# Reordering the TensorE and ScalarE streams of a slot-pipelined Fourier-attention kernel

## What was changed

No operation is added, removed or resized; the order of the streams changes.

- PE: in a slot, `nB` is filled before `dC`; both halves of `attend` stood in every even slot, one ahead of `dC` and one ahead of `nC`; now one half stands in each slot, behind all fills, and starts one slot earlier in the count (`u - 5` for `u - 6`). The side work of place 1 moves behind the `nA` fill.
- ACT: for head `i`, the near reciprocal moves ahead of the sine of `nB` (same slot, `2i+2`); the first part of the bowl moves ahead of `nB` (slot `2i+3`); line and the second part of the bowl move from slot `2i+4` into slot `2i+3`, behind `nA` and `nC`; the two squares move from slot `2i+5` to the end of slot `2i+4`.
- POOL: `quotient` is as before (fold of `den`, fold of `num`, side work, the score products of the head before, then the scaled folds); only the last head's score products are issued one tick earlier.
- Two of the side steps on PE and two on ACT (`keep_turned` and `turn_batch` for `o` and `ffn`) move by one place within their slot.

```diff
--- before.py
+++ after.py
@@ -475,7 +475,7 @@
             for t in range(NTICK):
                 if 0 <= t - 1 < NPAIR:
                     share_out(t - 1)
-                if t == 3:
+                if t == 2:
                     score(NHEAD - 1)
                 if 2 <= t < NSLOT - NUNIT:
                     side(NUNIT + t)
@@ -597,11 +597,11 @@
                         second_piece(ahead, 0)
                 behind, at = u // UB - 1, (u % UB, place)
                 if 0 <= behind < B:
-                    if at == (7, 4):
+                    if at == (7, 3):
                         keep_turned("o", behind)
                     if at in ((11, 1), (11, 3)):
                         normalise("ffn", behind, place // 2)
-                    if at == (13, 4):
+                    if at == (13, 3):
                         keep_turned("ffn", behind)
                 if 1 <= behind <= B:
                     if at == (0, 3):
@@ -710,26 +710,26 @@
                     first_num(u + 1)
                 if u % 2 == 1 and 0 <= u - 7 < 2 * NHEAD:
                     copy_av((u - 7) // 2)
-                if u % 2 == 0 and 0 <= u - 4 < 2 * NHEAD:
-                    make_line((u - 4) // 2)
-                    make_bowl((u - 4) // 2, 1)
-                side(u, 1)
+                if u % 2 == 1 and 0 <= u - 3 < 2 * NHEAD:
+                    make_bowl((u - 3) // 2, 0)
+                if u % 2 == 0 and 0 <= u - 2 < 2 * NHEAD:
+                    near_reciprocal((u - 2) // 2)
                 if this:
                     sines(u, "nB")
-                if u % 2 == 0 and 0 <= u - 2 < 2 * NHEAD:
-                    near_reciprocal((u - 2) // 2)
-                if u % 2 == 1 and 0 <= u - 5 < 2 * NHEAD:
-                    first_square((u - 5) // 2)
-                if u % 2 == 1 and 0 <= u - 3 < 2 * NHEAD:
-                    make_bowl((u - 3) // 2, 0)
+                side(u, 1)
                 side(u, 2)
                 if nxt:
                     sines(u + 1, "nA")
+                if u % 2 == 1 and 0 <= u - 3 < 2 * NHEAD:
+                    make_line((u - 3) // 2)
                 side(u, 3)
                 if this:
                     sines(u, "nC")
-                if u % 2 == 1 and 0 <= u - 5 < 2 * NHEAD:
-                    second_square((u - 5) // 2)
+                if u % 2 == 1 and 0 <= u - 3 < 2 * NHEAD:
+                    make_bowl((u - 3) // 2, 1)
+                if u % 2 == 0 and 0 <= u - 4 < 2 * NHEAD:
+                    first_square((u - 4) // 2)
+                    second_square((u - 4) // 2)
                 side(u, 4)
 
             def exponentials(p, e):
@@ -1283,11 +1283,11 @@
                         project_v(ahead)
                 behind, at = u // UB - 1, (u % UB, place)
                 if 0 <= behind < B:
-                    if at == (7, 2):
+                    if at == (7, 1):
                         turn_batch("o", behind)
                     if at[0] == 8:
                         project_o(behind, place - 1)
-                    if at == (13, 2):
+                    if at == (13, 1):
                         turn_batch("ffn", behind)
                     if at == (14, 2):
                         gate(behind)
@@ -1364,7 +1364,6 @@
 
             def slot(u):
                 this, nxt = 0 <= u < NUNIT, 0 <= u + 1 < NUNIT
-                serves = u % 2 == 0 and 0 <= u - 6 < 2 * NHEAD
                 if this:
                     fill(u, "dB", taken["nB"], u)
                 if nxt:
@@ -1373,19 +1372,17 @@
                     fill(u + 1, "d0", taken["nA"], u + 1)
                     fill(u + 1, "n0", taken["nC"], u)
                     fill(u + 1, "dA", act_done["d0"], u + 2)
-                if serves:
-                    attend((u - 6) // 2, 0)
+                if this:
+                    fill(u, "nB", taken["dB"], u + 1)
+                    fill(u, "dC", *((act_done["n0"], u + 2) if nxt else (taken["nC"], u)))
+                if nxt:
+                    fill(u + 1, "nA", taken["dA"], u + 2)
                 side(u, 1)
                 if this:
-                    fill(u, "dC", *((act_done["n0"], u + 2) if nxt else (taken["nC"], u)))
-                    fill(u, "nB", taken["dB"], u + 1)
-                if nxt:
-                    fill(u + 1, "nA", taken["dA"], u + 2)
-                if serves:
-                    attend((u - 6) // 2, 1)
+                    fill(u, "nC", taken["dC"], u + 1)
+                if 0 <= u - 5 < 2 * NHEAD:
+                    attend((u - 5) // 2, (u - 5) % 2)
                 side(u, 2)
-                if this:
-                    fill(u, "nC", taken["dC"], u + 1)
 
             def logits(p):
 
```

## The computation

```python
diff = q[:, :, :, None, :] - k[:, :, None, :, :]
near0 = jnp.abs(diff) < 1e-08
safe = jnp.where(near0, jnp.float32(1.0), diff)
s = jnp.where(near0, R, jnp.sin(R * safe) / safe)
score = jnp.prod(s, axis=-1)
a4 = score ** 4
attn = a4 / (jnp.sum(a4, axis=-1, keepdims=True) + EPS)
out = jnp.einsum('bhqk,bhkd->bhqd', attn, v)
```

## Where the time went without the edit

| | |
|---|---|
| time, median of 3 | 1489.06 us (1488.77 to 1489.09) |
| the profiled execution | 1487.53 us, span 1485.8 us |
| ACT busy | 1122.6 us (76%) |
| DVE busy | 1114.0 us (75%) |
| POOL busy | 1097.8 us (74%) |
| PE busy | 1053.7 us (71%) |
| granted TensorE clock | 1.0 |

### One profiled run, no edit

The page is one execution under the profiler, slowest core; times in us unless marked ns, Lnnn a source line. Parts: engine busy times, 40 slices in busy tenths (PEclk is TensorE's granted clock), DMA queues, the critical chain, the costliest instruction groups (busy, mean ns, idle before and its releaser), DMA issues.

```text
span 1485.8 us, 17375 instructions
## 1 busy us (share of the span) xinstructions
PE 1053.7 (71%) x4820; PEld 513.1 (35%) x4820; DVE 1114.0 (75%) x1432; ACT 1122.6 (76%) x1691; POOL 1097.8 (74%) x864
## 2 busy tenths in 40 slices
PE   4566766666676667666766676656776699999998
PEld 3112322222232223222322232212222466666666
DVE  0788889888978897888878887988888566664343
ACT  2688889888888888888888888888878666554332
POOL 3389798988888898889888988898878956442000
PEclk9999999999999999999999999999999999999999
DMA  2300000000000000000000000000000000000000
GB/s 69 99 9 27 10 6 19 18 8 6 24 13 9 7 25 12 8 6 21 12 8 8 23 12 7 10 22 9 6 6 1 2 2 3 2 1 2 8 8 15
DMA packets 29078, 20.80 MB, mean 14 GB/s; under 512 B 6572, under 2 KB 25622, under 8 KB 28982
## 3 DMA queue, kind: packets, MB, share of 16 engines
q1 hardware_dynamic: 28406, 19.43, 4.6%
q10 hardware_dynamic: 576, 0.26, 0.1%
HBM read 12.33 MB, written 7.34 MB: 13 GB/s over the span
## 4 chain that ended last, share of the span: by engine, by line
PE 37%; ACT 27%; issue 20%; DVE 14%; POOL 2%; SPq 1%; DMA 0%; DVEq 0%; ACTq 0%; POOLq 0%
DVE num L974 11%; PE pair L1348 11%; ACT pair L663 11%; PE pair L1510 4%; PE pair L1498 4%; ACT num L657 3%; ACT eight L669 3%; ACT score L692 3%; PE pair L1190 3%; PE pair L1360 2%; PE pair L1445 2%; PE pair L1320 2%; PE pair L1404 2%; PE pair L1418 2%; DVE den L981 2%
## 5 line engine op out<-in xcount | busy, mean ns | idle before, releaser
L1348 PE MATMUL pair<-q_op,k_op 10*128 10x512 bf16 x2048 | 517.1, 603 | 396.4 <-DVE num L974 313.8
L974 DVE SCALAR_TENSOR_TENSOR num<-pair,num 128x1024 f32<-128x1024 f32 x384 | 460.7, 1219 | 123.9 <-ACT pair L663 121.5
L981 DVE SCALAR_TENSOR_TENSOR den<-pair,den 128x1024 f32<-128x1024 f32 x384 | 460.8, 1217 | 56.3 <-PE pair L1348 53.8
L663 ACT ACTIVATE pair<-pair 128x1024 f32<-128x1024 f32 x384 | 380.7, 1003 | 66.2 <-PE pair L1348 64.9
L1348 PEld LDWEIGHTS pair<-q_op,k_op 10*128 10x128 bf16 x2048 | 95.5, 100 | 744.5 <-DVE num L974 388.6
L424 POOL TENSOR_TENSOR eight<-num 128x1024 f32<-128x1024 f32 x64 | 151.1, 2361 | 88.4 <-DVE num L974 88.1
L650 ACT ACTIVATE den<-pair 128x1024 f32<-128x1024 f32 x128 | 130.9, 1022 | 73.3 <-PE pair L1348 71.9
L424 POOL TENSOR_TENSOR head<-eight 128x512 f32<-128x512 f32 x128 | 162.5, 1270 | 10.0
L451 POOL TENSOR_TENSOR eight<-eight 128x1024 f32<-128x1024 f32 x64 | 150.5, 2352 | 20.1 <-ACT eight L669 19.3
L424 POOL TENSOR_TENSOR eight<-den 128x1024 f32<-128x1024 f32 x64 | 150.6, 2354 | 16.3 <-DVE den L981 16.2
L657 ACT ACTIVATE num<-pair 128x1024 f32<-128x1024 f32 x128 | 131.2, 1025 | 28.2 <-PE pair L1348 23.1
(11 more groups left out here) (207 smaller groups left out, 1493.5 us busy)
## 6 DMA issues: line engine op xcount, KB each, us to landing
k_op<-k_pieces SPq DMA_DIRECT2D x256, 12.0 KB
q_op<-q_pieces SPq DMA_DIRECT2D x256, 12.0 KB
q_pieces<-piece SPq DMA_DIRECT2D x48, 64.0 KB, 1.5
k_pieces<-piece SPq DMA_DIRECT2D x48, 64.0 KB, 1.6
xs<-in_x SPq DMA_DIRECT2D x16, 64.0 KB, 2.7
w_sb<-in_w SPq DMA_DIRECT2D x1, 1024.0 KB
out<-h SPq DMA_DIRECT2D x4, 256.0 KB, 2.3
q_op<-in_q_rows SPq DMA_DIRECT2D x16, 40.0 KB
```

Source lines behind the costliest of these rows:

```text
L663: nc.scalar.activation(a[:, :], a[:, :], ACT.Sin).then_inc(act_done[c], 1)
L974: nc.vector.scalar_tensor_tensor(n, pair[PAIR[c]][:, :], scale, n, ALU.mult, ALU.mult).then_inc(taken[c], 1)
L981: nc.vector.scalar_tensor_tensor(d, pair[PAIR[c]][:, :], 1.0, d, ALU.mult, ALU.mult).then_inc(taken[c], 1)
L1348: mm = nc.tensor.matmul(a[:, t * 512:(t + 1) * 512], k_op[j][r:r + ROWS, lane, par * P:(par + 1) * P], q_op[j][r:r + ROWS, :, lane, :], st ...
```

## Forecast, written ahead of the run

The prediction took the handing of PSUM pairs between engines as the bound: 8 to 9 us a batch of DVE's waits would go, about 65 us over eight batches, giving 1424 us, between 1396 and 1458.

## Measured

Change in run time: -4.6%.

| | before | after |
|---|---|---|
| time, median | 1489.01 us (1488.77 to 1489.09) | 1420.45 us (1420.24 to 1421.90) |
| ratio | | 0.9542, 95% interval 0.9525 to 0.9558 |
| profiled span | 1485.8 us | 1418.8 us |
| end of the last Fourier multiply | 1167 us | 1100 us |
| one batch of 16 slots, mean of six | 141.1 us | 132.7 us |

A forecast was written before the change was run, and what follows sets the result against it.

The forecast's parts named there:

- The share of the waits that would go, 40%: Fourier slots: some 40% of DVE's two waits, about 22 us a batch, would go, 8 to 9 us a batch.
- the hand-over of PSUM pairs bounds the slots: Fourier slots: no engine is full; DVE waited 110.5 us for sines and 42.4 us for fills over seven batches.
- about 145 us: Fourier slots: length of one batch before the change, in which POOL was busy for 126.9 us.
- fewer small operations between the sines: ACT's stream: its small operations are spread, so fewer stand between the sines; no size of its own.
- the attention product, 1.03 us: PE's stream: this half of the products stood ahead of the dC and nB fills; DVE waited 1.32 us there.
- filling nB ahead of dC: PE's stream: the sine of nB can run while DVE works on the denominators; no size of its own.
- the earlier near reciprocal: ACT's stream: started ahead of the sine of nB, for which POOL had waited 0.99 us.
- GpSimd's busy time sets the floor: Fourier slots: POOL's 127 us a batch against 145 allows 144 us in all at most, which will not be reached.
- three tighter places: ACT waits for POOL at near reciprocal, bowl and squares; 1 us a head net costs 64 us; slower: 0.08.

## Afterwards

### Why the prediction was right, and where its steps missed

The forecast was 1424 us (1396 to 1458), and the kernel took 1420.45 us where it had taken 1489.01 us, ratio 0.9542 (0.9525 to 0.9558). The main cause: in the Fourier slots VectorE stood waiting for chunks that TensorE and ScalarE delivered late because other work stood ahead of them in their own in-order streams. The change moved that work behind. Over seven batches VectorE's waits for sines fell from 110.5 to 35.1 us. The change's two halves were run alone: TensorE's new stream alone took 1453.22 us (36 us faster), ScalarE's alone 1458.27 us (31 us faster), and the product of their ratios, 0.9551, is the whole within its interval. The share of the waits that would go, 40%, was not worked out from anything, so that it came out at 40% is in part luck.

1. That the hand-over of PSUM pairs bounds the slots, and no engine's load: right. DVE's waits for sines and fills fell from 152.9 us to 92.3 us over seven batches, by 40%, as forecast. All of that came from the sines, though; the waits for fills rose from 42.4 to 57.2 us. A batch went from 141.1 to 132.7 us, 8.4 us less, where 8 to 9 were forecast. DVE's gaps in front of its chunks fell by 7.7 us a batch, so they account for nearly all of it. The forecast's "about 145 us" for a batch was the length of the stretch that it had read, 4 us too long. With the right length the two waits are 21 and not 22 us a batch, and 40% of them is still 8 to 9 us.

2. That fewer small operations between the sines would help: right, and it is the half that ScalarE brought. DVE's gap before nA, 0.56 us in even and 0.83 us in odd slots, fell to 0.02 and 0.03 us with ScalarE's part alone. Part came back: the two squares now end the even slot, ScalarE takes up the next d0 later, and dA's gap in odd slots rose from 0.13 to 0.59 us (1.5 us a batch of that in a single slot, where the first square also waits for GpSimd); before nC it rose from 0.08 to 0.54 us in odd slots. So ScalarE's part took 3.6 us off a batch, where the gap before nA alone would have given 8 times 1.34 us, or 10.7 us.

3. That the attention product, 1.03 us, was what delayed dC by 1.32 us: mis-sized. In the same gap stood a side projection of 1.20 us. With only the attention products put back in their old places the changed kernel lost 7 us; with only the side matmuls of `side(u, 1)` put back ahead of nB and dC, 23 us, although only seven of 16 slots have any. The 23 us overstate what moving them gained: some 7 of them come from slot 7 of each batch, where the turn of `o` now stood ahead of the fills, as it had not in the kernel before, and with the attention products already back the side matmuls cost 9 us. They weigh more than the products either way. The prediction named the side matmuls in half a sentence and gave the weight to the smaller of the two. What neither the prediction nor its account of the change named is that the side matmuls of `side(u, 2)` moved as well, from ahead of the nC fill to behind it. With TensorE's whole stream put back, VectorE waited 8.3 us a batch for nC; with the attention products and `side(u, 1)` put back, but `side(u, 2)` left behind nC and the new fill order and turns kept, 5.1 us, while the wait for nB differed by 0.2 us a batch. These two kernels stand 21 us apart, and no run tells how much of it is `side(u, 2)`.

4. That filling nB ahead of dC lets its sine run under the denominators: of little weight. With only this order put back the changed kernel lost 5 us, little above the 3.4 us to which the runs can tell such a cost; with the attention products back as well the order added 3 us, which is below that. In the kernel before VectorE waited only 0.07 us for nB in an even slot and not at all in an odd one, so there was little to win there. What the order is worth when side work stands ahead of the fills was not run by itself.

5. That the earlier near reciprocal would help because GpSimd waited 0.99 us for it: the wait went (17.1 us before from 100 to 1117 us; 0.4 us in the whole span after), the benefit did not follow by that way. With one of GpSimd's products of each head left out (83 us of its work) the kernel before took 1488.37 us, ratio 0.9994 (0.9984 to 1.0003). GpSimd's load cost nothing there, and with less to do it waited 51.8 us for the near reciprocal, with no change in the time. What the move of the near reciprocal did bring is in point 2: it left the space between two sines.

6. That GpSimd's busy time sets the floor: not shown, and misleading. After the change GpSimd is busy for 127.5 us of 137 and holds 55% of the chain that ended last, but with the same product left out (79 us of its work) the changed kernel took 1414.11 us, 6.3 us less. That is a net figure: one slot of each batch, in which ScalarE waits for GpSimd's score products, took 8.52 us instead of 9.97 us, but two small VectorE operations that end only behind GpSimd's took 1.39 us for 0.43 and 1.53 us for 0.57. By these durations the product might be worth up to about 19 us (an estimate), of 79. The Trainium skill, "Perfetto Trace Analysis", section "Identifying the Most-Contended Engine", takes the engine with the highest occupancy as the bottleneck, to be optimized first; in these slots that is GpSimd, and by the two measurements it was worth 0 us before and 6 us after. The Trainium skill, the same page, section "Optimization Strategy", advises to find the gaps between an engine's slices and what blocks them. Applied to VectorE, this agrees with the trace: 7.7 us of its gaps went with 8.4 us of the batch.

7. That ScalarE would now wait for GpSimd at three tighter places, the way to a slower kernel: the waits are there and small, 13.7 us for the score products ahead of the first square and 3.3 us for the folded denominator ahead of the bowl, 17 us over seven batches, or 0.3 us a head against the 1 us a head that the forecast priced at 64 us. They are not free: once in a batch ScalarE waits 1.6 us for the score products and VectorE 2.0 us behind it, and that slot took 9.97 us where it had taken 8.41 us.

Not tried: `side(u, 2)` ahead of nC by itself, the fill order with `side(u, 1)` ahead of it, and what the single moves in ScalarE's stream are worth apart; the gaps before nA show only that taken together they clear the space between the sines.

### What to carry to other kernels

When several in-order engines share a few buffers and all are 85% busy, look at what stands in each stream ahead of the operation that the next engine waits for, and move behind it everything that nobody needs soon; two such moves on two engines gave 36 and 31 us here, and together 68.6 us. Judge the pieces by what they hold up, the rare ones as well: put back alone, side work in seven of 16 slots cost 23 us, and the attention products that stood in every second slot 7 us. When pieces are put back one by one, list every statement that still differs before the remainder is given to one of them. Before calling the fullest engine the bound, leave out a piece of its work and see whether the time follows.

### What the runs showed that was not expected

- An engine can lie on 55% of the chain that ended last and be busy for 93% of a stretch, and still give back only 6.3 us for 79 us of work taken from it. The chain's share did not tell what the work was worth.
- A small VectorE operation took 0.43 us in one kernel and 1.39 us in another; in both it ended 0.15 us behind the GpSimd operation that was under way when it began. Work taken from GpSimd moved its other operations in time, and two VectorE operations of each batch grew by 1.9 us together.
- Pieces on one engine did not add: with the side work back, putting the attention products back as well made the kernel 7 us faster, while alone that cost 7 us. The two large parts on different engines did add (0.9755 times 0.9791 against 0.9542).
- Work moved behind the last fill of a slot is ahead of the first fill of the next. Where a convolution stood there too, ScalarE waited 1.80 us for d0, and two slots of each batch took 17.70 us against 16.44 us with the attention products in their old places. The slot ahead of them gave 0.72 us of that back, and over the whole slot sequence the move of the products still gained 7 us.
